# Cross attention: half of the probability scaling goes from VectorE to GpSimd

### What is the reference?

```python
q = _split_heads(x_q @ wq.T + bq)
k = _split_heads(x_kv @ wk.T + bk)
v = _split_heads(x_kv @ wv.T + bv)
scores = jnp.einsum('bhqd,bhkd->bhqk', q, k) * scale
attn = jax.nn.softmax(scores, axis=-1)
out = jnp.einsum('bhqk,bhkd->bhqd', attn, v)
...
return out @ wo.T + bo
```

### What was edited?

GpSimd scales groups 0 and 1 of the probabilities and VectorE groups 2 and 3; each has a semaphore of its own, and TensorE waits for VectorE's ahead of groups 2 and 3 and for GpSimd's ahead of groups 0 and 1. VectorE forms the reciprocals of a batch only when GpSimd has scaled the batch before. In GpSimd's list of a batch the scaling comes behind the weight split, and `attn_split` moves from ahead of the weight split to behind the scaling.

```diff
+            def normalise(b):
+                pool.wait_ge(s["rsum_ready"], b + 1)
+                pair = probs[:, 0:2, 0:KC * P]
+                nc.gpsimd.tensor_tensor(pair, pair, rsum[:, 0:2].unsqueeze(2).to_broadcast([P, 2, KC * P]), ALU.mult)\
+                  .then_inc(s["norm_pool"], 1)
...
-                if r == 1 and not (isinstance(j, int) and j == 0):
-                    attn_split(j - 1)
                 if isinstance(j, int) and j >= 6:
                     m = (j - 6) * 4 + r
                     split_piece(j, r, wout_hi[:, m], wout_lo[:, m])
                 else:
                     cols = bass.ds((j * 2 + r // 2) * WC, WC)
                     split_piece(j, r, wqkv_hi[:, r % 2, cols], wqkv_lo[:, r % 2, cols])
+                normalise(b)
+                if r == 1 and not (isinstance(j, int) and j == 0):
+                    attn_split(j - 1)
...
-            def normalise(b, par):
+            def normalise(b, par, first):
 
                 dve.wait_ge(s["probs_ready"], b * NG + NG)
+                if not first:
+                    dve.wait_ge(s["norm_pool"], b)
                 nc.vector.reciprocal(rsum[:], sums[par][:]).then_inc(s["rsum_ready"], 1)
                 dve.wait_ge(s["rsum_ready"], b + 1)
-                for g in (2, 0):
-                    pair = probs[:, g:g + 2, 0:KC * P]
-                    nc.vector.tensor_tensor(pair, pair, rsum[:, g:g + 2].unsqueeze(2).to_broadcast([P, 2, KC * P]), ALU.mult)\
-                      .then_inc(s["norm_ready"], 1)
+                pair = probs[:, 2:4, 0:KC * P]
+                nc.vector.tensor_tensor(pair, pair, rsum[:, 2:4].unsqueeze(2).to_broadcast([P, 2, KC * P]), ALU.mult)\
+                  .then_inc(s["norm_dve"], 1)
...
-                        pe.wait_ge(s["norm_ready"], b * 2 + (1 if g else 2))
+                        pe.wait_ge(s["norm_dve" if g else "norm_pool"], b + 1)
```

More of the change, by code:

```diff
@@ L212, in perceiver @@
         names += """cT_ps cT_hi_ready cT_lo_ready k_ps k_act k_last v_ps v_ready s_ps nmax_ready probs_ready pT_ps
-            pT_act pT_dve rsum_ready norm_ready o_ps o_taken attn_ready""".split()
+            pT_act pT_dve rsum_ready norm_dve norm_pool o_ps o_taken attn_ready""".split()
         names += """at_hi_ready at_lo_ready y_ps x1_ready""".split()
@@ L905, in step @@
                     take(b - 1, second)
-                normalise(b, par)
+                normalise(b, par, first)
                 if not last:
```

### What does the profiler show before the change?

The page is one execution under the profiler, slowest core; times in us unless marked ns, Lnnn a source line. Parts: engine busy times, 40 slices in busy tenths (PEclk is TensorE's granted clock), DMA queues, the critical chain, the costliest instruction groups (busy, mean ns, idle before and its releaser), DMA issues.

```text
span 652.4 us, 13341 instructions
## 1 busy us (share of the span) xinstructions
PE 618.8 (95%) x4260; PEld 523.9 (80%) x4260; DVE 504.6 (77%) x931; ACT 338.4 (52%) x780; POOL 368.2 (56%) x393
## 2 busy tenths in 40 slices
PE   4999999999999989899999988999999999999997
PEld 4888888888888877678888877888888888888884
DVE  6588888898899988977877778556677777777773
ACT  3666667666766650533344456464444444444441
POOL 2365253443458764455555784047777777777950
PEclk9899999999999999989999998899999999999999
DMA  6221211212112001100000001002975555555501
GB/s 215 106 74 49 62 59 48 72 53 68 48 48 72 17 0 38 45 1 2 1 0 1 18 1 49 0 18 64 210 179 137 138 143 143 145 145 145 129 1 64
DMA packets 37820, 45.77 MB, mean 70 GB/s; under 512 B 6218, under 2 KB 29348, under 8 KB 37668
## 3 DMA queue, kind: packets, MB, share of 16 engines
q1 hardware_dynamic: 37796, 45.46, 26.4%
HBM read 44.14 MB, written 1.31 MB: 70 GB/s over the span
## 4 chain that ended last, share of the span: by engine, by line
PE 71%; DVE 15%; ACT 7%; issue 5%; DMA 1%; DVEq 0%; SPq 0%; ACTq 0%
PE ps L1221 19%; PE ps L1222 18%; PE ps L1223 18%; PE ps L1289 4%; PE ps L1301 3%; ACT probs L599 3%; PE ps L1316 3%; DVE probs L881 3%; ACT sc L684 2%; PE ps L1437 2%; PE ps L1447 2%; PE ps L1258 1%; DVE nmax L866 1%; DVE rsin L976 1%; DVE rcos L971 1%
## 5 line engine op out<-in xcount | busy, mean ns | idle before, releaser
L1151 DVE TENSOR_TENSOR h_lo<-hid,h_hi 128x512 fp32r<-128x512 f32 x80 | 72.5, 945 | 62.4 <-ACT h_hi L776 62.4
L495 POOL TENSOR_TENSOR w_hi<-w_raw,ones 128x256 fp32r<-128x256 f32 x80 | 76.4, 954 | 72.2 <-PE ps L1223 72.2
L776 ACT ACTIVATE h_hi<-hid 128x512 fp32r<-128x512 f32 x80 | 46.3, 624 | 80.9 <-PE ps L1223 78.6
L497 POOL TENSOR_TENSOR w_lo<-w_raw,w_hi 128x256 fp32r<-128x256 f32 x80 | 83.7, 1046 | 6.3
L599 ACT ACTIVATE probs<-ps,nmax 128x257 f32<-128x257 f32 x128 | 59.1, 475 | 38.0 <-DVE nmax L866 38.0
L390 POOL TENSOR_TENSOR qd<-q,halfmask 128x256 f32<-128x256 f32 x32 | 23.6, 736 | 96.4 <-PE ps L1289 75.6
L1167 DVE TENSOR_TENSOR hid<-hid,cwb 128x512 f32<-128x512 f32 x64 | 71.9, 1161 | 0.8 <-ACT hid L766 0.6
L766 ACT ACTIVATE hid<-ps,hbias 128x512 f32<-128x512 f32 x80 | 55.1, 689 | 33.5 <-PE ps L1223 30.7
L1221 PE MATMUL ps<-xT_hi,w_hi 128*128 128x512 f32 x160 | 64.1, 400 | 4.0 <-ACT sc L684 3.1
L483 POOL TENSOR_TENSOR rot<-rcos,rbias 128x512 f32<-128x512 f32 x28 | 36.0, 1287 | 54.5 <-DVE rcos L971 54.5
L1222 PE MATMUL ps<-xT_lo,w_hi 128*128 128x512 f32 x160 | 64.0, 400 | 0.0
(11 more groups left out here) (214 smaller groups left out, 1747.5 us busy)
## 6 DMA issues: line engine op xcount, KB each, us to landing
cwb<-cw_scratch SPq DMA_DIRECT2D x64, 256.0 KB, 4.0
c_raw<-in_ctx SPq DMA_DIRECT2D x32, 256.0 KB, 2.7
w_raw<-in_L_ffn_w SPq DMA_DIRECT2D x64, 128.0 KB, 3.5
wraw<-in_L_attn_qkv_w SPq DMA_DIRECT2D x24, 128.0 KB, 2.1
w_raw<-in_L_ffn_sw SPq DMA_DIRECT2D x16, 128.0 KB, 2.5
resid<-in_x SPq DMA_DIRECT2D x2, 512.0 KB, 4.0
w_raw<-in_L_attn_qkv_b SPq DMA_DIRECT2D x1, 1024.0 KB, 4.9
wraw<-in_L_attn_out_w SPq DMA_DIRECT2D x8, 128.0 KB, 2.0
```

Of the source, the lines that this page charges most:

```text
L495: nc.gpsimd.tensor_tensor(hi, raw, one, ALU.mult).then_inc(s["ffn_hi_ready"], 1)
L497: return nc.gpsimd.tensor_tensor(lo, raw, f32(hi), ALU.subtract)
L776: nc.scalar.activation(h_hi[par][:, i * HT:(i + 1) * HT], hid[par][:, i * HT:(i + 1) * HT], ACT.Copy)\
L1151: nc.vector.tensor_tensor(h_lo[par][:, cols], hid[par][:, cols], f32(h_hi[par][:, cols]), ALU.subtract)\
```

### What were the times without the change?

| | |
|---|---|
| median of 3 runs | 654.26 us (652.04 to 654.81) |
| profiled execution | 654.09 us, its span 652.4 us |
| TensorE busy in the span | 618.8 us (95%) |
| VectorE busy | 504.6 us (77%) |
| GpSimd busy | 368.2 us (56%) |
| ScalarE busy | 338.4 us (52%) |
| VectorE scaling `probs`, 64 operations | 53.6 us, 878 ns each (shortest 684, median 693, longest 1245) |

### What happened to the run time?

New time over old: 0.9966, so close to no change.

The changed kernel takes 651.75 us (median of 10 runs, 648.24 to 653.46) against 654.12 us (median of 10 runs of the kernel before): a ratio of 0.9966 with a 95% interval of 0.9952 to 0.9981, that is 2.4 us faster and inside half a per cent. The forecast was 652.3 us.

The account below looks back on a forecast made before the run. TensorE was taken to set the cross attention's pace, 6.47 us per undisturbed batch. Minus 5.5 us for disturbed batches, plus 1.9 for late value bias and plus 2 for GpSimd's list made about minus 2: 652.3 us, range 646.5 to 658.5.

Parts of the forecast that it names:

- The disturbed batches come back near 6.5 us: Cross attention: batches slowed by GpSimd's tile split (7.13 us, the next 6.70) return near 6.5 us, minus 5.5 us.
- an excess of 6 to 7: Cross attention: six disturbed pairs at 0.9 us and the last eight batches put 6 to 7 us over the floor.
- GpSimd ends 1.5 to 1.75 us after the reciprocal: Each cross-attention batch: GpSimd's scaling ends then, where VectorE's pair needed 1.30 us undisturbed.
- most of the slip is absorbed: Transposes and next scores slip 0.1 to 0.3 us, mostly hidden in TensorE's 0.34 us wait before the next mix.
- Two of the last eight batches cost 2 us: Late cross attention: GpSimd's split, rotation and scaling add up to about 7.5 us in two batches, plus 2 us.
- The late value bias costs 1.9 us: Behind the last normalisation: value-bias operations ready at about 247.9 us, TensorE starts on them at about 246.0, plus 1.9 us.
- The way to the slower side: Cross attention: mutual slowing exposes 0.2 us in all 32 batches, 659 us with the tail; slower by over 0.5%: 0.23.

### Why was the prediction right, and where it was not?

The forecast was 652.3 us, a gain of 2 us; 651.75 us was measured, a gain of 2.4 us with a ratio of 0.9966 (0.9952 to 0.9981).

**The main cause is pace, not the division of labour.** Before the change GpSimd ran a batch ahead, and when it split a finished attention tile, it met VectorE's scaling of the probabilities. Batches then took 7.1 instead of 6.48 us, and the next ones 6.7. In the last eight steps of the loop, where it also rotates a bias, it met the scaling in each batch. The change makes GpSimd wait for each batch's reciprocals; it then splits weights and tiles mostly while VectorE is not scaling, and the loop fell from 209.83 to 205.63 us.

With the wait alone, all of the scaling left on VectorE, the loop took 202.62 us and the kernel 649.67 us; there GpSimd waited for VectorE's scaling of the batch, and the tile split came behind that wait. So the wait is worth 7.2 us of the loop, 2.7 us of it in the last eight steps (54.4 to 51.7 us). Moving half of the scaling to GpSimd takes 3.0 us of that back (2.1 us between the medians, 649.67 and 651.75). With the tile split put back ahead of the weight split in the changed kernel, the kernel took 651.05 us, so its new place is not the cause either.

How the two engines met, in the timeline of the kernel before:

```profile
84.84 0.74 POOL L403 TENSOR_TENSOR xT_hi<-attnT,ones 128x256 f32 x1 [2.12 <-DVE attnT L894]
...
84.93 2.33 DVE L881 TENSOR_TENSOR probs<-probs,rsum 128x512 f32<-128x512 f32 x2
...
85.75 0.97 POOL L406 TENSOR_TENSOR xT_lo<-attnT,xT_hi  x1 [0.17 <-POOL xT_hi L403]
...
86.67 1.18 POOL L395 TENSOR_TENSOR wqkv_hi<-wraw,ones 128x256 f32 x1
...
87.18 0.69 DVE L872 COPY kT<-kl 128x2 f32 x1
...
199.68 1.88 DVE L881 TENSOR_TENSOR probs<-probs,rsum 128x512 f32<-128x512 f32 x2
```

GpSimd's first operation had started and kept its 0.74 us; VectorE's pair stretched from 1.30 to 2.33 us, GpSimd's later ones from 0.73 to 0.97 and 1.18 us. The last row is a batch with a bias rotation, its pair at 1.88 us. In the changed kernel VectorE starts 0.05 us ahead, its scaling keeps 0.69 us, and GpSimd's takes 1.54 instead of 1.04 us; the small key copy behind VectorE's scaling, 0.16 us alone, takes 1.00 us and ends with GpSimd's operation (137.29 + 1.00 against 136.73 + 1.54). The Trainium skill, page "SBUF — State Buffer", section "Who interferes with whom", says that a VectorE instruction with two SBUF inputs contends with a GpSimd instruction that reads SBUF, that this is an exclusive lock, and that the order of issue decides who blocks. The trace agrees on who blocks; by a full block GpSimd would have ended 1.68 us after its start (0.69 - 0.05 + 1.04, an estimate from the rows), and it took 1.54.

Point by point:

- *The disturbed batches come back near 6.5 us, minus 5.5 us.* They did, and more came back: the wait took 7.2 us out of the loop, where the forecast had read an excess of 6 to 7. The reason was half right: the forecast credited it to VectorE having one scaling less together with the later split, and with all of the scaling left on VectorE the wait did more.
- *GpSimd ends 1.5 to 1.75 us after the reciprocal, and most of the slip is absorbed*, so that the sum has no term for it. It ends 1.62 us after it (136.73 + 1.54 against 136.47 + 0.18), save in two late batches. Absorbed it was not quite: in every second batch the transposes take 1.16 instead of 1.04 us, and the batch behind it takes 6.6 instead of 6.49 us. Up to the first of the late batches that makes 1.8 us against the run with the wait alone.
- *Two of the last eight batches cost 2 us, because GpSimd's list is too long.* They are there, the batches behind the last two tile splits: GpSimd is still at its weight split when the reciprocals come, and TensorE waits 0.55 and 0.89 us for its scaling. This term was oversized: from the first of them to the end the loop took 33.44 us against 32.26 us with the wait alone, 1.2 us instead of 2. With the 1.8 us above it makes up the 3.0 us between the two loops. The loop as a whole was put at minus 3.5 us and measured minus 4.2.
- *The late value bias costs 1.9 us.* TensorE waited 2.07 us for it, and with the same wait, at the upper clock, the stretch behind the loop took 12.43 instead of 10.50 us: 1.9. The profiled execution shows 14.01 us, since the matmuls behind the wait ran at a granted clock of 0.61, mostly at the lower of TensorE's two levels (1.2 and 2.4 GHz); that execution took 653.46 us, 1.7 over the median. The engine had stood for 2.07 us before the clock fell, but with the tile split put back a wait of 2.08 us was followed by the upper clock, though TensorE had been as busy before (5.38 of 8.14 us from the last reciprocal on, here 5.37 of 8.13); what brought it down stays open. Three more of the ten executions had a mean granted clock as low over the span (0.983 or 0.984, 652.02 to 652.60 us); where theirs fell, no trace shows. With the last bias rotation moved behind the value bias the wait went away, the stretch took 10.52 us, and the kernel 648.35 us.
- *The way to the slower side, that both engines slow each other in every batch and GpSimd ends 2 us or more after the reciprocal.* They do meet in nearly every batch now, but VectorE starts first and loses nothing on its scaling, and GpSimd ends at 1.62 us; only in the two late batches does it end after 2.4 us.

By stages, minus 4.2 us in the loop and plus 1.9 us behind it make minus 2.3 us, and the medians say minus 2.4. The forecast's three terms (minus 5.5, plus 1.9, plus 2) add up to minus 1.6 us, which it called about minus 2. That it came so close is in part luck: 7.2 us came back instead of 5.5, the slip cost 1.8 us instead of nothing, and the long list 1.2 instead of 2, and these three misses nearly cancel.

### What carries over to other kernels?

When two engines disturb each other, first try to let the helper wait for the engine on the path before dividing that engine's work: here the wait with all of the work left in place gave 4.4 us and the wait with half of the work moved 2.4 us. A helper that ran ahead and is tied to the loop's pace takes all that stands behind the loop in its list along; what the next stage needs first must stand first in that list (2.07 us of waiting here, gone with one reordering). Read a gain by stages and from more than one trace: here the lower clock of the profiled execution hid 1.6 us of it.

### What had not been expected of the hardware

Which engine pays depends on who starts: with VectorE 0.05 us ahead its 128x512 scaling kept 0.69 us in 30 of the 32 batches, and GpSimd paid 0.50 us; with GpSimd 0.09 us ahead VectorE's pair paid 1.03 us. A copy of 128x2 elements, 0.16 us alone, took 1.00 us behind GpSimd's operation; in the batches shown this cost nothing, since VectorE then waited for TensorE's transposes (0.37 and 0.24 us).
